# Group 6's output steps given turns of their own, engine by engine, in an eight-core cross-attention and experts kernel

## The chip, the cores and the metric

The kernel runs on the 8 cores of one Trainium2 chip (two dies of four cores). Each core computes 128 of the 1024 tokens; nothing is exchanged between cores. The metric is the device time of the slowest core in microseconds. The kernel before took 376.07 us, the median of three runs (375.71 to 376.76).

## The reference, cut to what matters

Four residual steps are applied to x (1024 tokens of 128): a linear layer with the mean of the context, a layer of 8 experts, a cross-attention, and a second layer of 8 routed experts with one shared. The change touches the attention alone:

```python
Q, K, V = proj(layernorm(x), Wq, bq), proj(ctx, Wk, bk), proj(ctx, Wv, bv)   # 16 heads of 64; ctx has 6404 keys
scores = einsum('bhqd,bhkd->bhqk', Q, K) / sqrt(64)
attn = softmax(scores, axis=-1)
context = einsum('bhqk,bhkd->bhqd', attn, V)
x = x + einsum('bse,de->bsd', heads_joined(context), Wo)
```

## The kernel before, in words

**Groups, steps, turns.** The attention takes two heads at a time: 8 groups (`GROUPS`), numbered 0 to 7. A group's 6404 keys are 51 tiles of 128, worked through in 13 steps (`STEPS`) of four tiles, the last of three. So there are 104 steps (`TOTAL`), numbered through: step 103 is the last of group 7, step 90 the last of group 6. The queries are multiplied with Wq and Wk beforehand, and Wv with Wo, so that the scores and the weighing work on the context itself.

**One step on five engines.** TensorE makes a step's scores (lines 737 to 741) in three products of half-width parts; ScalarE copies them from PSUM to a ring of 23 slots in SBUF (`evacuate_whole`, line 855); VectorE takes the running maximum (line 1010). When a group's maximum is known it is turned, reduced, and spread over the keys, and VectorE subtracts it from every step of the group (`subtract_shift`, line 1052); ScalarE raises the step to its exponential (`raise_step`, line 865); GpSimd works out the low part that the high 16 bits leave, the "rest" (`rest`, line 953); and TensorE weighs the context with both parts (`weigh`, lines 763 to 765: 24 matmuls for a step of four tiles, 18 for one of three), adding into one PSUM bank for each group. Four late steps (93, 96, 99 and 102) are raised twice by ScalarE (line 864, into a PSUM bank that scores no longer need), and their rest is taken by VectorE (`rest_late`, line 1057) instead of GpSimd.

**The order is written out by hand.** Every engine runs the same loop over turns t, 0 to 124 (`TURNS`), and in turn t does its part of different steps: from group 2 on, scores of step t, subtraction of step t - 15 (`SHIFT_LAG`), exponential and rest of step t - 16 (`EXP_LAG`), weighing of step t - 21 (`WEIGH_LAGS`). From turn 104 on no scores are left. The engines aren't in step with each other: a turn is a place in an engine's program, not a time, and semaphores hold an engine where it needs another's work. What stands later in an engine's program can't pass what waits.

**A group's output.** When a group's 13 steps are weighed, six output steps follow: VectorE takes the reciprocal of the summed weights (`invert`, line 1064, waits for the group's last weighing); ScalarE scales the two heads by it (`scale_output`, line 880); TensorE turns them (`turn_output`, line 784); ScalarE copies the turned block from PSUM (`take_weighted`, line 887); TensorE multiplies it with the folded value weights (`output`, line 791); VectorE adds the product to x (`add_output`, line 1071). `groups_out` says in which turn a group has a given step: a base turn, (g + 1) * 13 + the weighing's lag, and an offset for each step (`SCALE_AT`, `TURN_OUT_AT`, `TAKE_AT`, `OUT_AT`, `ADD_AT`). For group 6 (`GROUPS - 2`) the base turn is 112, and `PUT_OFF = 4` is added to all its offsets: reciprocal and scaling in turn 116, turning and copy in 118, product and adding in 119. Group 7's output comes after the loop and is done by VectorE instead of ScalarE (lines 1108 to 1117).

**Where in a turn they stand.** On VectorE the reciprocal stands ahead of the turn's subtraction, the adding behind the subtraction and the late rest. On ScalarE the scaling and the copy stand behind the turn's exponential. On TensorE the turning and the product stand ahead of the turn's weighing. So group 6's scaling stands between exps 100 and 101 on ScalarE, its copy between exps 102 and 103; on TensorE the turning is ahead of weighing 97, the product ahead of weighing 98.

**The queues beside.** SP waits until the last score is made and then loads the last layer's gate and down weights into the freed region (`on_sync`, line 680); GpSimd takes four gate rests behind its last rest (line 964). After the loop the last layer begins with a layer norm of x and 9 experts (line 1158 on).

Of the kernel before, what the change touches and what calls it, by code (L numbers as in the profile page):

```python
# [28 lines left out]
GROUPS = HEADS // PAIR  # L29
# [3 lines left out]
STEPS = -(-UNITS // 2)  # L33
# [10 lines left out]

TURN_AT, SHIFT_AT, DIAGONAL_AT, SPREAD_AT = 1, 1, 1, 2

SCALE_AT, TURN_OUT_AT, TAKE_AT, OUT_AT, ADD_AT = 0, 2, 2, 3, 3

PUT_OFF = 4

LATE_RESTS = [TOTAL - STEPS + s for s in (2, 5, 8, 11)]

# [35 lines left out]
def place(t):  # L88
    return divmod(t, STEPS)


def weigh_lag(g):
    return WEIGH_LAGS[min(g, len(WEIGH_LAGS) - 1)]


def weighed_at(t):
    return [w for w in range(max(0, t - WEIGH_LAGS[-1]), min(TOTAL, t)) if w + weigh_lag(place(w)[0]) == t]


def groups_out(t, after):  # L100

    return [g for g in range(GROUPS - 1) if (g + 1) * STEPS + weigh_lag(g) + after + (PUT_OFF if g == GROUPS - 2 else 0) == t]


TURNS = TOTAL + WEIGH_LAGS[-1]
# [498 lines left out]
def attention(nc, ctx, psum, x, ident, eps, ident16, ones, ones16, ops, aw, first, experts):  # L604
# [62 lines left out]
    def units_of(s):  # L667
        return min(2, UNITS - 2 * s)
# [14 lines left out]
    def on_tensor(pe):  # L683
# [121 lines left out]
        for t in range(TURNS):  # L805
            ended, since = place(t)
            turns = 1 <= ended <= GROUPS and since == TURN_AT
            spreads = 1 <= ended <= GROUPS and since == (LAST_SPREAD_AT if ended == GROUPS else SPREAD_AT)
            if t < TOTAL:
                for i in range(units_of(place(t)[1])):  # L810
                    scores(t, i)
                if t == 0:
                    make_key_bias(1)
                if t in QUERY_AT:
                    query(QUERY_AT[t])
                if t == QUERY_BK_AT:
                    query_bk_out()
                if turns:
                    turn_maxima(ended - 1)
                if t in FOLD_AT:  # L820
                    pe.wait_ge(aw.values_loaded, 32)
                    fold_values(FOLD_AT[t])
                if t == VALUE_BIAS_AT:
                    value_bias_out()
            for g in groups_out(t, TURN_OUT_AT):
                turn_output(g)
            for g in groups_out(t, OUT_AT):
                output(g)
            for w in weighed_at(t):
                for i in range(units_of(place(w)[1])):  # L830
                    weigh(w, i)
            if t >= TOTAL and turns:
                turn_maxima(ended - 1)
            if spreads:
                spread_shift(ended - 1)
# [4 lines left out]
    def on_scalar(act):  # L840
        def evacuate(t, i):
            s = place(t)[1]
            u, w = unit_at(t, i), unit_tiles(2 * s + i) * ROWS
            act.wait_ge(score_full, u + 1)
            if i == 0 and t >= SLOTS:
                act.wait_ge(pv_done, t - SLOTS + 1)
            nc.scalar.activation(slot(t)[:, i * BANK:i * BANK + w], bank(u)[:, 0:w], ACT.Copy).then_inc(evacuated, 1)  # L847

        def evacuate_whole(t):
            s = place(t)[1]  # L850
            w = step_tiles(s) * ROWS
            act.wait_ge(score_full, units_by(t))
            if t >= SLOTS:
                act.wait_ge(pv_done, t - SLOTS + 1)
            nc.scalar.activation(slot(t)[:, 0:w], score_ps[t % 2][:, 0:w], ACT.Copy).then_inc(evacuated, units_of(s))  # L855

        def raise_step(t):
            w = step_tiles(place(t)[1]) * ROWS
            act.wait_ge(shift_done, t + 1)
            if t in LATE_RESTS:  # L860
                late = LATE_RESTS.index(t)
                if late >= 2:
                    act.wait_ge(late_rest, late - 1)
                nc.scalar.activation(score_ps[late % 2][:, 0:w], slot(t)[:, 0:w], ACT.Exp, scale=EXP_SCALE)
            nc.scalar.activation(slot(t)[:, 0:w], slot(t)[:, 0:w], ACT.Exp, scale=EXP_SCALE).then_inc(exp_done, 1)  # L865

        def make_diagonal(g):
            act.wait_ge(rows_ready, g + 1)
            if g:
                act.wait_ge(shift_full, g)  # L870
            for j in range(PAIR):
                last = nc.scalar.activation(diagonal[:, j * TOK:(j + 1) * TOK], ident[:], ACT.Copy, scale=row_shift[:, j:j + 1])
            last.then_inc(diagonal_ready, 1)

        def scale_output(g):
            act.wait_ge(inverted, g + 1)
            if g:
                act.wait_ge(out_turned, g)
            for j in range(PAIR):
                last = nc.scalar.activation(scaled[:, j * D:(j + 1) * D], pv(g)[:, j * ROWS:j * ROWS + D], ACT.Copy, scale=inverse[:, j:j + 1])  # L880
            last.then_inc(scaled_ready, 1)

        def take_weighted(g):
            act.wait_ge(out_turned, g + 1)
            if g:
                act.wait_ge(out_full, g)
            nc.scalar.activation(weighted[:], turned_ps(g), ACT.Copy).then_inc(weighted_ready, 1)

        def take_high(p):
            act.wait_ge(query_full, p + 1)  # L890
            act.wait_ge(key_bias_taken, 2 if p else 1)
            for i in range(2):
                h = 2 * p + i
                last = nc.scalar.activation(ops.q_h[:, h * TOK:(h + 1) * TOK], query_ps(p)[:, i * TOK:(i + 1) * TOK], ACT.Identity,
                                            bias=key_bias[:, h:h + 1])
            last.then_inc(q_high, 1)

        def take_folded(half):
            for i in range(2):
                act.wait_ge(folded_values[i], half + 1)  # L900
                heads = slice(half * 8 * D, (half + 1) * 8 * D)
                nc.scalar.activation(ops.value_out[:, heads].rearrange("p (n two d) -> p n two d", two=2, d=D)[:, :, i, :],
                                     fold_ps[i].rearrange("p (n d) -> p n d", d=D), ACT.Copy).then_inc(fold_taken, 1)

        ln2.scalar(act)
        nc.scalar.activation(ops.table_warmer[:, 2:3], ones[:, 0:1], ACT.Exp)
        take_high(0)

        for t in range(TURNS):
            if t < WHOLE_FROM:  # L910
                evacuate(t, 0)
                if units_of(place(t)[1]) > 1:
                    evacuate(t, 1)
                if t in QUERY_AT:
                    take_high(QUERY_AT[t])
            elif t < TOTAL:
                evacuate_whole(t)
            if t - 1 in FOLD_AT:
                take_folded(FOLD_AT[t - 1])
            r = t - EXP_LAG  # L920
            if 0 <= r < TOTAL:
                raise_step(r)
            ended, since = place(t)
            if 1 <= ended <= GROUPS and since == DIAGONAL_AT:
                make_diagonal(ended - 1)
            for g in groups_out(t, SCALE_AT):
                scale_output(g)
            for g in groups_out(t, TAKE_AT):
                take_weighted(g)

        nc.scalar.activation(ops.table_warmer[:, 3:4], ones[:, 0:1], ACT.Sqrt)
# [35 lines left out]
    def on_vector(dve):  # L967
# [107 lines left out]
        take_low(0)  # L1075

        for t in range(TURNS):
            for g in groups_out(t, 0):
                invert(g)
            ended, since = place(t)  # L1080
            if 1 <= ended <= GROUPS and since == SHIFT_AT:
                make_shift(ended - 1)
            if t < TOTAL and place(t)[1] == STEPS - 1:
                last_maximum(t)
            elif t < WHOLE_FROM:
                for i in range(units_of(place(t)[1])):
                    maximum(t, i)
                if t == 0:
                    take_key_bias(1)
                if t in QUERY_AT:  # L1090
                    take_low(QUERY_AT[t])
                if t == QUERY_BK_AT:
                    take_query_bk()
            elif t < TOTAL:
                maximum_whole(t)
            if t == VALUE_BIAS_AT:
                dve.wait_ge(bias_full, 1)
                nc.vector.tensor_tensor(x[:], x[:], value_bias_ps, ALU.add).then_inc(bias_added, 1)
            b = t - SHIFT_LAG
            if 0 <= b < TOTAL:  # L1100
                subtract_shift(b)
            if b in LATE_REST_AT:
                rest_late(LATE_REST_AT[b])
            for g in groups_out(t, ADD_AT):
                add_output(g)

        g = GROUPS - 1
# [248 lines left out]
```

## Time and profile before

| | |
|---|---|
| median of three runs | 376.07 us (375.71 to 376.76) |
| span of the profiled execution, slowest core | 373.5 us (cores 371.0 to 373.5) |
| TensorE busy | 353.6 us, 95% |
| VectorE / ScalarE / GpSimd busy | 298.9 / 260.0 / 242.8 us |
| DMA | 21.04 MB, mean 56 GB/s |

The profiled execution was recorded on all eight cores; its span is the time from a core's first instruction to its last. What lies around the span (launch and end) isn't in the profile; the median of the three runs is 2.57 us above the span, their lowest and highest 2.2 and 3.3. The page shows the slowest core, core 4; the views can be asked of every core. A timeline row gives start, duration, engine, line, operation, tiles and shape, count, and in brackets the idle time of the engine ahead of it with what ended it.

### The profile page before, as it was taken

How to read it: one execution, taken by the hardware profiler on the slowest of the kernel's cores; microseconds unless marked ns; L12 is line 12 of the kernel's file. 1: busy time of each engine (PE TensorE's matmuls, PEld its weight loads, DVE VectorE, ACT ScalarE, POOL GpSimd, SP SyncE). 2: the span in 40 equal slices, each digit the busy share in tenths (PEclk: the TensorE clock that was granted, in tenths of full speed). 3: DMA queues.
4: the chain of work that ended last, by engine and by line, in shares of the span. 5: the costliest groups of instructions: out<-in, count | busy, mean ns of one | idle time of the engine just before them, and what ended most of it. 6: DMA issues, size and time to landing. Idle time of an engine off the chain costs nothing.

```text
span 373.5 us, 10598 instructions; the slowest of 8 cores (371.0 to 373.5 us)
## 1 busy us (share of the span) xinstructions
PE 353.6 (95%) x4541; PEld 331.6 (89%) x4541; DVE 298.9 (80%) x415; ACT 260.0 (70%) x353; POOL 242.8 (65%) x160
## 2 busy tenths in 40 slices
PE   2999999989999999999999999999999999958997
PEld 1989899879999899989999999999999999958897
DVE  4742489889999898989898989998898889961643
ACT  3575689688788777877776878777777866880321
POOL 3545597068677677878787778667766768983500
PEclk9999999999999999999999999999999999979999
DMA  7999704300000000000000000000000019300000
GB/s 193 300 328 333 270 2 136 118 3 2 2 2 3 2 2 2 2 3 0 2 2 2 3 2 2 2 3 2 2 2 2 2 51 348 115 0 2 2 2 9
DMA packets 5296, 21.04 MB, mean 56 GB/s; under 512 B 873, under 2 KB 1282, under 8 KB 4866
## 3 DMA queue, kind: packets, MB, share of 16 engines
q1 hardware_dynamic: 5250, 20.37, 16.8%
q8 instruction: 36, 0.59, 0.7%
q14 instruction: 10, 0.08, 0.1%
HBM read 20.30 MB, written 0.07 MB: 55 GB/s over the span
## 4 chain that ended last, share of the span: by engine, by line
PE 77%; DVE 10%; ACT 4%; DMA 3%; issue 2%; SPq 2%; DVEq 0%; ACTq 0%
PE psum L737 11%; PE psum L741 11%; PE psum L738 11%; PE psum L763 10%; PE psum L765 10%; PE psum L764 10%; DVE score_ring L1052 5%; DMA score_ring<-in_up 3%; PE psum L1204 2%; PE psum L509 2%; PE psum L496 2%; ACT score_ring L855 1%; DVE running_max L1010 1%; PE psum L131 1%; PE psum L791 1%
## 5 line engine op out<-in xcount | busy, mean ns | idle before, releaser
L953 POOL TENSOR_TENSOR score_ring<-score_ring 128x1024 f16<-128x1024 f32 (+1 forms) x100 | 186.1, 1865 | 77.8 <-ACT score_ring L865 77.5
L763 PE MATMUL psum<-ctx_h,score_ring 128*128 128x129 f16 x816 | 145.0, 222 | 0.4 <-POOL score_ring L953 0.3
L765 PE MATMUL psum<-ctx_h,score_ring 128*128 128x129 f16 x816 | 145.0, 221 | 0.0
L764 PE MATMUL psum<-ctx_l,score_ring 128*128 128x128 f16 x816 | 144.9, 220 | 0.0
L1052 DVE TENSOR_TENSOR score_ring<-score_ring,psum 128x1024 f32<-128x1024 f32 (+1 forms) x104 | 123.0, 1190 | 0.5 <-PE psum L779 0.5
L855 ACT ACTIVATE score_ring<-psum 128x1024 f32<-128x1024 f32 (+1 forms) x91 | 91.7, 1007 | 42.7 <-issue 27.2
L865 ACT ACTIVATE score_ring<-score_ring 128x1024 f32<-128x1024 f32 (+1 forms) x104 | 107.4, 1037 | 15.3 <-DVE score_ring L1052 14.2
L737 PE MATMUL psum<-region 128*128 128x256 f16 x408 | 111.3, 273 | 1.6 <-DVE running_max L1010 1.3
L741 PE MATMUL psum<-region 128*128 128x256 f16 x408 | 111.2, 273 | 0.2 <-DVE region L980 0.2
L738 PE MATMUL psum<-region 128*128 128x256 f16 x408 | 111.2, 273 | 0.0
L1010 DVE TENSOR_TENSOR running_max<-psum,running_max 128x1024 f32<-128x1024 f32 x77 | 94.1, 1222 | 19.7 <-ACT score_ring L855 16.4
L764 PEld LDWEIGHTS psum<-ctx_l,score_ring 128*128 128x128 bf16 x816 | 80.8, 99 | 1.0
L763 PEld LDWEIGHTS psum<-ctx_h,score_ring 128*128 128x128 bf16 x816 | 80.3, 98 | 1.5 <-ACT score_ring L865 0.5
L765 PEld LDWEIGHTS psum<-ctx_h,score_ring 128*128 128x128 f16 x816 | 80.2, 98 | 0.0
L737 PEld LDWEIGHTS psum<-region 128*128 128x128 f16 x408 | 40.1, 98 | 7.1 <-DVE running_max L1010 2.6
L741 PEld LDWEIGHTS psum<-region 128*128 128x128 f16 x408 | 39.9, 98 | 5.1 <-DVE region L980 0.5
L738 PEld LDWEIGHTS psum<-region 128*128 128x128 f16 x408 | 39.9, 98 | 3.6
L847 ACT ACTIVATE score_ring<-psum 128x512 f32<-128x512 f32 (+1 forms) x26 | 15.2, 589 | 4.2 <-PE psum L741 3.3
L405 POOL TENSOR_TENSOR region<-score_ring,region 128x896 f16<-128x896 f32 (+2 forms) x8 | 13.7, 1737 | 6.1 <-ACT region L418 5.3
L131 PE MATMUL psum<-ones 128*128 128x128 bf16 x229 | 16.2, 235 | 0.0
L1224 ACT ACTIVATE score_ring<-psum 128x512 f32<-128x512 f32 x9 | 5.4, 597 | 15.0 <-PE psum L1195 15.0
L999 DVE TENSOR_TENSOR running_max<-psum,running_max 128x512 f32<-128x512 f32 x22 | 14.6, 689 | 1.4 <-ACT score_ring L847 1.4
(170 smaller groups left out, 365.0 us busy)
## 6 DMA issues: line engine op xcount, KB each, us to landing
ctx_raw<-in_up SPq DMA_DIRECT2D x1, 2304.0 KB, 9.0
region<-in_gate SPq DMA_DIRECT2D x1, 2304.0 KB, 9.8
region<-in_down SPq DMA_DIRECT2D x1, 2304.0 KB, 15.8
score_ring<-in_ctxT SPq DMA_DIRECT2D x5, 448.0 KB, 6.9
score_ring<-in_up SPq DMA_DIRECT2D x4, 512.0 KB, 15.3
score_ring<-in_down SPq DMA_DIRECT2D x4, 512.0 KB, 16.4
ctx_raw<-in_ctx_tiles SPq DMA_DIRECT2D x5, 384.0 KB, 17.5
ctx_raw<-in_ctx_tiles SPq DMA_DIRECT2D x3, 448.0 KB, 17.7
```

The costliest lines, as they stand in the source:

```text
L131: nc.tensor.matmul(bank[:, 0:P], ones16[:], ones16[:], start=True, stop=True)
L737: nc.tensor.matmul(out, ops.ctxT_h[:, keys], ops.q_h[:, q], start=True, stop=False)
L738: nc.tensor.matmul(out, ops.ctxT_l[:, keys], ops.q_h[:, q], start=False, stop=False)
L741: last = nc.tensor.matmul(out, ops.ctxT_h[:, keys], ops.q_l[:, q], start=False, stop=True)
L763: nc.tensor.matmul(out, high(t)[:, p], ops.ctx_h[:, tile, 0:AUG], start=begin, stop=False, skip_group_check=True)
L764: nc.tensor.matmul(out[:, 0:D], high(t)[:, p], ops.ctx_l[:, tile, :], start=False, stop=False, skip_group_check=True)
L765: last = nc.tensor.matmul(out, low(t)[:, p], ops.ctx_h[:, tile, 0:AUG], start=False, stop=end, skip_group_check=True)
L855: nc.scalar.activation(slot(t)[:, 0:w], score_ps[t % 2][:, 0:w], ACT.Copy).then_inc(evacuated, units_of(s))
L865: nc.scalar.activation(slot(t)[:, 0:w], slot(t)[:, 0:w], ACT.Exp, scale=EXP_SCALE).then_inc(exp_done, 1)
L953: nc.gpsimd.tensor_tensor(low(t)[:, 0:w], slot(t)[:, 0:w], high(t)[:, 0:w], ALU.subtract).then_inc(rest_done, 1)
L1010: nc.vector.tensor_tensor(running, scores, running, ALU.max).then_inc(max_done, units_of(s))
L1052: nc.vector.tensor_tensor(by_tile, by_tile, spread(g).unsqueeze(1).to_broadcast([P, n, ROWS]), ALU.subtract).then_inc(shift_done, 1)
```

## The change

Instead of one offset added to all of group 6's output steps, each step has its own. Groups 0 to 5 keep their turns. Group 6's reciprocal and scaling go from turn 116 to 112, its copy from 118 to 114, its turning from 118 to 116; its product and its adding stay in turn 119. On ScalarE the scaling then stands between exps 96 and 97 and the copy between exps 98 and 99; on VectorE the reciprocal stands ahead of subtraction 97; on TensorE the turning stands ahead of weighing 95.

```diff
--- before.py
+++ after.py
@@ -44,9 +44,11 @@
 
 TURN_AT, SHIFT_AT, DIAGONAL_AT, SPREAD_AT = 1, 1, 1, 2
 
-SCALE_AT, TURN_OUT_AT, TAKE_AT, OUT_AT, ADD_AT = 0, 2, 2, 3, 3
-
-PUT_OFF = 4
+
+OUTPUT_AT = {"invert": 0, "scale": 0, "turn": 2, "take": 2, "output": 3, "add": 3}
+
+
+LAST_BUT_ONE_AT = {"invert": 0, "scale": 0, "turn": 4, "take": 2, "output": 7, "add": 7}
 
 LATE_RESTS = [TOTAL - STEPS + s for s in (2, 5, 8, 11)]
 
@@ -97,9 +99,9 @@
     return [w for w in range(max(0, t - WEIGH_LAGS[-1]), min(TOTAL, t)) if w + weigh_lag(place(w)[0]) == t]
 
 
-def groups_out(t, after):
-
-    return [g for g in range(GROUPS - 1) if (g + 1) * STEPS + weigh_lag(g) + after + (PUT_OFF if g == GROUPS - 2 else 0) == t]
+def groups_out(t, what):
+    at = lambda g: (LAST_BUT_ONE_AT if g == GROUPS - 2 else OUTPUT_AT)[what]
+    return [g for g in range(GROUPS - 1) if (g + 1) * STEPS + weigh_lag(g) + at(g) == t]
 
 
 TURNS = TOTAL + WEIGH_LAGS[-1]
@@ -822,9 +824,9 @@
                     fold_values(FOLD_AT[t])
                 if t == VALUE_BIAS_AT:
                     value_bias_out()
-            for g in groups_out(t, TURN_OUT_AT):
+            for g in groups_out(t, "turn"):
                 turn_output(g)
-            for g in groups_out(t, OUT_AT):
+            for g in groups_out(t, "output"):
                 output(g)
             for w in weighed_at(t):
                 for i in range(units_of(place(w)[1])):
@@ -923,9 +925,9 @@
             ended, since = place(t)
             if 1 <= ended <= GROUPS and since == DIAGONAL_AT:
                 make_diagonal(ended - 1)
-            for g in groups_out(t, SCALE_AT):
+            for g in groups_out(t, "scale"):
                 scale_output(g)
-            for g in groups_out(t, TAKE_AT):
+            for g in groups_out(t, "take"):
                 take_weighted(g)
 
         nc.scalar.activation(ops.table_warmer[:, 3:4], ones[:, 0:1], ACT.Sqrt)
@@ -1075,7 +1077,7 @@
         take_low(0)
 
         for t in range(TURNS):
-            for g in groups_out(t, 0):
+            for g in groups_out(t, "invert"):
                 invert(g)
             ended, since = place(t)
             if 1 <= ended <= GROUPS and since == SHIFT_AT:
@@ -1101,7 +1103,7 @@
                 subtract_shift(b)
             if b in LATE_REST_AT:
                 rest_late(LATE_REST_AT[b])
-            for g in groups_out(t, ADD_AT):
+            for g in groups_out(t, "add"):
                 add_output(g)
 
         g = GROUPS - 1
```

## Rows read from the trace of the kernel before

**Rows 1.** The page's 40 slices: TensorE's busy tenths and its granted clock.
```profile
PE   2999999989999999999999999999999999958997
...
PEclk9999999999999999999999999999999999979999
```

**Rows 2.** The view of cores: span and mean granted clock.
```profile
core 3: 372.8 us, clock 1.000
core 4: 373.5 us, clock 0.991
...
core 7: 371.9 us, clock 1.000
```

**Rows 3.** Stretches of core 4: busy us and count by engine, granted clock, DMA.
```profile
326.00:330.00 4.00, 1.60 (x27) 1.42 (x25) 4.00 (x5) 4.00 (x6) 3.13 (x3) 1.00 0.00 0
330.00:333.00 3.00, 1.66 (x24) 1.40 (x21) 1.79 (x3) 2.78 (x5) 2.74 (x2) 0.63 0.00 0
333.00:338.00 5.00, 5.00 (x45) 4.94 (x46) 1.24 (x2) 2.10 (x3) 4.31 (x4) 0.54 0.00 0
```

**Rows 4.** One stretch of core 3, same columns.
```profile
330.00:333.00 3.00, 1.80 (x26) 1.61 (x26) 3.00 (x3) 2.77 (x5) 2.38 (x2) 1.00 0.00 0
```

**Rows 5.** Timeline of TensorE, core 3, 328.2 to 335.6 us.
```profile
328.49 0.22 PE L765 MATMUL psum<-ctx_h,score_ring 128*128 128x129 f16 x1
...
331.11 0.44 PE L784 MATMUL psum<-ident,scaled 128*128 128x128 f32 x2 [2.39 <-ACT scaled L880]
...
331.38 0.22 PE L763 MATMUL psum<-ctx_h,score_ring 128*128 128x129 f16 x1
...
332.68 0.22 PE L765 MATMUL psum<-ctx_h,score_ring 128*128 128x129 f16 x1
...
334.56 0.71 PE L791 MATMUL psum<-value_out,weighted 128*128 128x128 f32 x4 [1.66 <-ACT weighted L887]
```

**Rows 6.** Timeline of TensorE, core 4, 319 to 327 us.
```profile
320.13 0.22 PE L763 MATMUL psum<-ctx_h,score_ring 128*128 128x129 f16 x1 [0.34 <-POOL score_ring L953]
...
326.86 0.22 PE L765 MATMUL psum<-ctx_h,score_ring 128*128 128x129 f16 x1
```

**Rows 7.** Timeline of VectorE, core 4, 320 to 344 us.
```profile
320.10 3.46 DVE L1052 TENSOR_TENSOR score_ring<-score_ring,psum 128x1024 f32<-128x1024 f32 x3
...
326.97 0.17 DVE L1064 RECIPROCAL inverse_sums<-psum 128x2 f32<-128x2 f32 x1
...
327.05 1.21 DVE L1052 TENSOR_TENSOR score_ring<-score_ring,psum 128x1024 f32<-128x1024 f32 x1
...
332.64 1.31 DVE L1057 TENSOR_TENSOR score_ring<-psum,score_ring 128x1024 f16<-128x1024 f32 x1 [1.21 <-ACT score_ring L865]
...
343.72 0.17 DVE L1064 RECIPROCAL inverse_sums<-psum 128x2 f32<-128x2 f32 x1 [9.24 <-PE psum L765]
```

**Rows 8.** Timeline of ScalarE, core 4, 322 to 333 us.
```profile
322.30 2.94 ACT L865 ACTIVATE score_ring<-score_ring 128x1024 f32<-128x1024 f32 x3
...
325.97 1.03 ACT L864 ACTIVATE psum<-score_ring 128x1024 f32<-128x1024 f32 x1 [0.73 <-DVE score_ring L1052]
...
328.82 0.60 ACT L880 ACTIVATE scaled<-psum,inverse_sums 128x128 f32<-128x128 f32 x2
...
329.33 1.05 ACT L865 ACTIVATE score_ring<-score_ring 128x1024 f32<-128x1024 f32 x1
...
330.60 1.03 ACT L864 ACTIVATE psum<-score_ring 128x1024 f32<-128x1024 f32 x1 [0.22 <-DVE score_ring L1052]
...
332.51 0.36 ACT L887 ACTIVATE weighted<-psum 128x256 f32<-128x256 f32 x1
```

**Rows 9.** Timeline of GpSimd, core 4, 324 to 335 us.
```profile
324.37 3.75 POOL L953 TENSOR_TENSOR score_ring<-score_ring 128x1024 f16<-128x1024 f32 x2 [0.68 <-ACT score_ring L865]
...
329.00 3.75 POOL L953 TENSOR_TENSOR score_ring<-score_ring 128x1024 f16<-128x1024 f32 x2 [0.87 <-ACT score_ring L865]
...
333.69 1.47 POOL L953 TENSOR_TENSOR score_ring<-score_ring 128x768 f16<-128x768 f32 x1 [0.94 <-ACT score_ring L865]
```

## The prediction

> **What bounds the kernel now.** I began with the page's slices, 40 of 9.34 us each: TensorE's row has a 9 nearly everywhere, and the one deep dip, a 5, stands in slice 36 (326.8 to 336.1 us), with the only dip of its clock's row in the same slice [rows 1]. There the scores are done and the last weighings run. So the question is what those weighings wait for. The view of cores comes second: the metric is the slowest core, and the cores end for two reasons. Core 4 is last at 373.5 us and had a mean clock of 0.991; core 3 ends at 372.8 with the full clock, because all of its work runs some 1.6 us later from the start on; the next core with a full clock, core 7, ends at 371.9 [rows 2].
>
> The view of stretches shows what the clock did. On core 4 TensorE is busy for only 1.60 of the 4.00 us from 326 to 330; then the granted clock is 0.63 and 0.54 in the next two stretches, that is mostly the lower level of 1.2 GHz, and the weighings run there at half pace [rows 3]. Core 3 has holes too, 1.80 of 3.00 us busy from 330 to 333, but keeps 1.00, that is 2.4 GHz [rows 4]. Of the eight cores, 0, 1, 4 and 5 show such a fall; on each it comes after the first hole, and no core shows one anywhere else before the last layer ends.
>
> The timeline of TensorE on core 3 names the holes [rows 5]. The last matmul of step 96's weighing starts at 328.49, and the next thing is the turn of group 6's output (L784) at 331.11, which waited for ScalarE's scaling (L880). Then comes step 97's weighing, last matmul at 332.68, and then group 6's product (L791) at 334.56, which waited for ScalarE's copy (L887). Both are output steps of a group whose own weighing had long ended; TensorE has weighings behind them in its program that can't pass.
>
> **What the change removes.** A weighing's matmuls start 56.6 ns apart: 119 intervals lie between 320.13 and 326.86 on core 4, which is steps 92 to 96 at 24 matmuls each [rows 6]. So a full step is 1.36 us and the last one, of 18 matmuls, 1.02 us. On core 3 the first hole is 331.11 less (328.49 + 0.06) = 2.56 us, the second 334.56 less (332.68 + 0.06) = 1.82 us; the view prints 2.39 and 1.66 since it lets a matmul's modelled end overlap. Sum: **4.38 us**. The turn itself (0.27 us until the next matmul [rows 5]) and the product (about 0.5 us) are in both kernels. All of the gain hangs on one question: is everything that the weighings need ready earlier than TensorE then comes to it? I followed this, in core 4's times, which are core 3's less 1.62.
>
> **The moved steps, engine by engine.** *VectorE.* The reciprocal moves from ahead of the subtraction of step 101 to ahead of that of step 97. It costs 0.08 us in the queue (326.97 to 327.05). It waits for step 90's weighing. TensorE began step 92 at 320.13 after a wait of 0.34 [rows 6], and step 91 takes 1.36, so step 90 was done by 318.4. VectorE comes to the new place when the first of the three subtractions that start at 320.10 ends, at 321.25 [rows 7]. Slack 2.8 us: no new wait. Queued behind it are subtractions 97 to 100 and one late rest, each 0.08 us later; from step 101 on the place that it left makes up for it.
>
> *ScalarE.* The scaling takes 0.51 us of the queue (328.82 to the next start at 329.33) and moves ahead of exp 97; the copy (0.27 us until the exp behind it) moves from ahead of exp 103 to ahead of the two exps of step 99 [rows 8]. The three exps that start at 322.30 are steps 96, 97 and 98, 0.97 us apart. New order: exp 96 at 322.30, scaling at 323.27, done at 323.87; exp 97 at 323.78, exp 98 at 324.75, copy at 325.72, first exp of step 99 at 326.05. In the trace that one starts at 325.97 after waiting 0.73 us for VectorE. So the two moved steps fill an idle stretch of 0.73 us with 0.78 us of work; that idle stretch is the cover, and without it 0.78 us would be pushed through every exp behind. After that exp 99 and 100 run as before, 101 is 0.4 us earlier (the scaling is gone from there), and step 102's first exp still starts at 330.60, since VectorE's subtraction 102 sets it.
>
> *GpSimd.* It works out the rests, some 1.87 us each, behind the exps. Rests 97 and 98 (324.37, two in 3.75) come 0.5 us later: done at 326.75 and 328.62. Rests 100 and 101 start at 329.05 instead of 329.00, done at 332.8; rest 103 about 0.3 us earlier, done at 334.9 [rows 9]. The late rests on VectorE keep their times: that of 99 follows subtraction 101 (327.05, 1.21 us) and takes 1.2, done at 329.4; that of 102 (332.64, 1.31 us) is done at 333.9 [rows 7].
>
> *TensorE.* Steps 92 to 94 run from 320.13 to 324.20. The turn now stands there and needs the scaling, done at 323.87: slack 0.33. Then 95 at 324.48, 96 at 325.84, 97 at 327.19 (rest 97: slack 0.4), product at 328.55 (copy done at 326.1: slack 2.4), 98 at 329.05 (0.4), 99 at 330.4 (late rest at 329.4: 1.0), 100 at 331.8 (0.8), 101 at 333.1 (rest 101: 0.3), 102 at 334.5 (0.6), 103 at 335.8 (0.9), end at 336.85, and group 7's reciprocal at 337.05. The product and the adding stay at their turns. No DMA is issued or passed by any moved step, and SP's queue is not touched; GpSimd's four gate rests behind rest 103 come 0.3 us earlier and are far ahead of their use.
>
> **The sum.** In the trace group 7's reciprocal starts at 343.72 on core 4 [rows 7] instead of at 337.05, so core 4 gains 6.7 us: the two holes, and the 2.3 us that the low clock cost on top. The end follows 29.8 us behind that reciprocal, all of it one chain through the last layer, which moves as a whole. Core 4 would end at 366.8, core 3 at 372.8 - 4.4 = 368.4, core 7 at 367.5. The slowest is then core 3, **368.4 us of span**, 5.1 less than 373.5. The time of the profiled execution is its span and what lies around it; the three runs' median, 376.07, is 2.57 above the span, and I keep that. That gives **371.0 us**, 1.3% faster.
>
> *Low bound:* if in the timed runs the slowest core is one like core 4, the gain is 6.7 us, 369.4. *High bound:* the price of the scaling's and the rests' thin slacks, which the trace of before can't show. From below it is nothing (the rests keep 0.3 us); from above, take GpSimd 1.5 us later than I worked out, the price of nearly one more rest: TensorE would end 1.2 us later and the time is 372.2.
>
> **A rule against it.** In the trace step 101's subtraction (327.05, 1.21 us) ended at 328.26, and its exp started only behind the scaling, at 329.33 [rows 7, 8]: ScalarE keeps to its program's order though data lies ready. The Trainium skill (TensorE: Matmul & The Clock Gate, section "Architectural detail: the array is 16× 32×32, not 1× 128×128") states that the queues of ScalarE and VectorE are strictly first in, first out. By that rule the copy, placed two turns before TensorE's turning in number, would hold up every exp behind it until TensorE gets there. By the times worked out above TensorE is there first and the sum is unchanged; by the rule with a late TensorE it is the fourth rival.
>
> **Rivals.**
> 1. *One hole stays.* The copy is late and the product still waits: the first hole alone goes, 2.56 us on core 3, time 372.8. Against it: the copy has 2.4 us to spare. Chance 0.04.
> 2. *GpSimd becomes the bound.* Rests 97, 98 and 101 have 0.3 to 0.4 us; if GpSimd slips by 1.5 us, 372.2. Against it: with the rests at the times of the old trace (103 done at 335.16 [rows 9]) TensorE could still end at 336.2. Chance 0.08.
> 3. *The clock still falls on a late core*, with smaller holes or for a reason that I can't see. Price: core 4's 2.3 us on core 3, time 373.3. Against it: every fall came after the holes. Chance 0.08.
> 4. *Slower: the copy blocks ScalarE.* It stands ahead of exps 99 to 103. ScalarE reaches it at 325.72 and TensorE's turn is done at about 324.65, so it costs nothing until the turn is 1.07 us late; from there each us pushes the exps, the late rests and the last weighings one for one. At 6.2 us late the gain of 5.1 is eaten, at 7.3 the kernel is slower by 0.3%. A clock at the lower level from step 87 to 94 would do it: core 4's 45 matmuls in 5.00 us [rows 3] are 0.11 us each, twice the pace, so the seven full steps and the one of 18 matmuls take 10.5 us more, and the time is 371.0 + 10.5 - 1.1 = 380.4. Against it: full pace up to 326.86 [rows 6]. Chance 0.06, half of it within the bound.
> That the change doesn't do what it says is excluded by the arithmetic of turns: groups 0 to 5 keep their places, and group 6's move as described.
>
> **The numbers.** Forecast 0.74, rivals 0.04, 0.08, 0.08 and 0.06. A measurement of this kernel tells about 0.3%, 1.1 us, from no change. Faster than that: all but rival 4, 0.94; within it 0.03; slower 0.03. The range, 369.6 to 373.0, runs from near core 4's gain to rivals 1 and 2; some of the low end, rival 3 and rival 4 are left out.
>
> **What would show it.** Right: the turn and the product show no idle time before them; the scaling stands between exps 96 and 97, with the 0.73 us wait before step 99 gone; TensorE's clock is 1.00 through the last weighings on all cores; group 7's reciprocal starts near 337 on a core with core 4's start; core 3, or whichever core starts latest, is the slowest. Wrong: an idle stretch on ScalarE ahead of the copy, released by L784; a wait of a weighing for L953 of over 0.5 us; VectorE idle before the reciprocal of group 6; a granted clock near 0.5 anywhere before the last layer.

## The result, and the profile after

The changed kernel took **370.06 us** (median of four runs, 369.71 to 370.63) beside 375.89 for the kernel before; the ratio is 0.9849 with a 95% interval of 0.9829 to 0.9868. The forecast was 371.0, in a range of 369.6 to 373.0. A later series gave 370.76 beside 376.57, ratio 0.9840 (0.9816 to 0.9865). In four executions of all those told of here the cores of a die, or of both, ran at a clearly lower clock and the time was 22 to 56 us longer; no time or ratio here counts them.

The lines of the changed kernel stand two further on (L784 is L786, L791 is L793, L880 is L882, L887 is L889, L953 is L955, L1052 is L1054, L1064 is L1066). First the page's slices, TensorE and its clock:

```profile
PE   3979999989999999999999999999999999998997
...
PEclk9989999999999999999999999999999999999999
```

The dip of slice 36 [rows 1] is gone from both rows; the one dip of the clock that is left, an 8 in slice 3, lies in the first two layers, ahead of the attention; the page shows core 2. The view of cores:

```profile
core 2: 368.8 us, clock 0.995
core 3: 367.0 us, clock 1.000
core 4: 367.2 us, clock 1.000
```

Core 4, last before, ends 6.3 us earlier; core 3, which started late in the execution before, does not here [rows 2]. Core 2 is last now, at 368.8: it begins the attention 1.7 us later than core 4, as core 3 did before. Its mean clock of 0.995 comes from that dip. There TensorE of core 2 waited 2.45 us for a DMA (`in_wk`, the loading of Wk), and the clock was then at 0.52; its row, then two stretches:

```profile
21.23 2.95 PE L453 MATMUL psum<-score_ring 64*128 64x129 f32 x24 [2.45 <-DMA score_ring<-in_wk]
```

```profile
18.00:21.00 3.00, 0.71 (x6) 0.53 (x6) 1.28 (x5) 0.31 (x2) 0.00 (x0) 1.00 1.04 401
21.00:24.00 3.00, 2.77 (x24) 2.66 (x24) 0.00 (x0) 0.88 (x2) 0.77 (x4) 0.52 0.96 193
```

The wait and the dip stand ahead of the late start; how much of the 1.7 us they make is not shown (core 3 before was as late with its clock at 1.00). In all rows of stretches the columns are the busy us of TensorE, its weight loads, VectorE, ScalarE and GpSimd, then the clock. Stretches of core 4, which answer to [rows 3]:

```profile
326.00:330.00 4.00, 4.00 (x70) 3.99 (x68) 4.00 (x5) 4.00 (x6) 3.59 (x3) 1.00 0.02 4
330.00:333.00 3.00, 3.00 (x57) 3.00 (x55) 1.88 (x2) 2.29 (x4) 3.00 (x2) 1.00 0.03 5
333.00:338.00 5.00, 4.44 (x79) 4.26 (x76) 2.00 (x4) 2.28 (x4) 4.36 (x5) 1.00 0.00 0
```

TensorE is busy for all of 326 to 333, where it was for 1.60 of 4.00 and 1.66 of 3.00 us, and the clock stays 1.00. In the timeline of TensorE on this core the last row with a wait before the end of group 7's weighing is the start of step 92's, which stands in [rows 6] too:

```profile
320.58 0.22 PE L765 MATMUL psum<-ctx_h,score_ring 128*128 128x129 f16 x1 [0.34 <-POOL score_ring L955]
```

The next row with an idle time is group 7's own turn, at 338.16. The turn and the product of group 6 run without a wait. ScalarE on core 4, to be held against [rows 8]:

```profile
322.72 1.04 ACT L867 ACTIVATE score_ring<-score_ring 128x1024 f32<-128x1024 f32 x1
323.67 0.61 ACT L882 ACTIVATE scaled<-psum,inverse_sums 128x128 f32<-128x128 f32 x2
324.17 2.00 ACT L867 ACTIVATE score_ring<-score_ring 128x1024 f32<-128x1024 f32 x2
326.07 0.38 ACT L889 ACTIVATE weighted<-psum 128x256 f32<-128x256 f32 x1
326.44 1.03 ACT L866 ACTIVATE psum<-score_ring 128x1024 f32<-128x1024 f32 x1
...
331.05 1.03 ACT L866 ACTIVATE psum<-score_ring 128x1024 f32<-128x1024 f32 x1 [0.71 <-DVE score_ring L1054]
```

The scaling stands between exps 96 and 97, the copy between exps 98 and 99, and the 0.73 us of waiting ahead of step 99's first exp is gone: the moved steps fill it. VectorE, against [rows 7], with both reciprocals, and GpSimd, against [rows 9]:

```profile
321.64 0.16 DVE L1066 RECIPROCAL inverse_sums<-psum 128x2 f32<-128x2 f32 x1
321.72 2.33 DVE L1054 TENSOR_TENSOR score_ring<-score_ring,psum 128x1024 f32<-128x1024 f32 x2
...
337.47 0.17 DVE L1066 RECIPROCAL inverse_sums<-psum 128x2 f32<-128x2 f32 x1 [2.88 <-PE psum L767]
```

```profile
325.31 3.75 POOL L955 TENSOR_TENSOR score_ring<-score_ring 128x1024 f16<-128x1024 f32 x2 [1.17 <-ACT score_ring L867]
329.47 3.75 POOL L955 TENSOR_TENSOR score_ring<-score_ring 128x1024 f16<-128x1024 f32 x2 [0.41 <-ACT score_ring L867]
333.87 1.47 POOL L955 TENSOR_TENSOR score_ring<-score_ring 128x768 f16<-128x768 f32 x1 [0.64 <-ACT score_ring L867]
```

Group 6's reciprocal starts with no idle time before it. From step 92's first matmul (320.58) to group 7's reciprocal (337.47) are **16.89 us**. Before it was 23.59 on core 4 (320.13 to 343.72) and 21.35 to 21.37 on the four cores whose clock held. I use this distance for the experiments, as it leaves out how long a core took to come to step 92, counted from its own first instruction. In the changed kernel it is 16.89 on all eight cores.

### The profile page after: what moved, and what is told of

Read it like the earlier page. It is cut to its first block, busy times and chain, and to the rows that moved or that the text cites. A ratio compares the mean times of both kernels' runs of the same rounds, so it can differ in the third digit from the quotient of the medians.

```text
span 368.8 us, 10598 instructions; the slowest of 8 cores (366.6 to 368.8 us)
## 1 busy us (share of the span) xinstructions
PE 351.4 (95%) x4541; PEld 329.6 (89%) x4541; DVE 299.0 (81%) x415; ACT 260.0 (70%) x353; POOL 242.7 (66%) x160
## 4 chain that ended last, share of the span: by engine, by line
PE 80%; DVE 5%; ACT 4%; DMA 4%; POOL 2%; issue 2%; SPq 1%; DVEq 0%; ACTq 0%
PE psum L739 11%; PE psum L765 11%; PE psum L743 11%; PE psum L740 11%; PE psum L767 11%; PE psum L766 11%; DMA score_ring<-in_wk 4%; POOL score_ring L955 2%; PE psum L1206 2%; PE psum L511 2%; ACT score_ring L857 1%; DVE running_max L1012 1%; PE psum L133 1%; DVE score_ring L1054 1%; PE psum L498 1%
## 5 line engine op out<-in xcount | busy, mean ns | idle before, releaser
L955 POOL TENSOR_TENSOR score_ring<-score_ring 128x1024 f16<-128x1024 f32 (+1 forms) x100 | 186.0, 1864 | 77.6 <-ACT score_ring L867 77.3
L765 PE MATMUL psum<-ctx_h,score_ring 128*128 128x129 f16 x816 | 143.1, 221 | 0.4 <-POOL score_ring L955 0.3
L767 PE MATMUL psum<-ctx_h,score_ring 128*128 128x129 f16 x816 | 143.2, 220 | 0.0
L766 PE MATMUL psum<-ctx_l,score_ring 128*128 128x128 f16 x816 | 143.1, 218 | 0.0
L1054 DVE TENSOR_TENSOR score_ring<-score_ring,psum 128x1024 f32<-128x1024 f32 (+1 forms) x104 | 123.1, 1191 | 0.5 <-PE psum L781 0.5
```

The lines of the kernel that those rows point to most:

```text
L765: nc.tensor.matmul(out, high(t)[:, p], ops.ctx_h[:, tile, 0:AUG], start=begin, stop=False, skip_group_check=True)
L766: nc.tensor.matmul(out[:, 0:D], high(t)[:, p], ops.ctx_l[:, tile, :], start=False, stop=False, skip_group_check=True)
L767: last = nc.tensor.matmul(out, low(t)[:, p], ops.ctx_h[:, tile, 0:AUG], start=False, stop=end, skip_group_check=True)
L955: nc.gpsimd.tensor_tensor(low(t)[:, 0:w], slot(t)[:, 0:w], high(t)[:, 0:w], ALU.subtract).then_inc(rest_done, 1)
L1054: nc.vector.tensor_tensor(by_tile, by_tile, spread(g).unsqueeze(1).to_broadcast([P, n, ROWS]), ALU.subtract).then_inc(shift_done, 1)
```

## The experiments

My theory: the whole gain is TensorE's two holes and the clock that falls after them, and it takes all of the moved steps in the right order, since TensorE and ScalarE each wait in program order. Each kernel ran beside the kernel before on its chip: the copy put back, the holes filled, the turn three turns later and all at the other groups' turns in a first series, where the kernel before took 376.85 us (28 runs); the others in the later one, where it took 376.57 and the changed kernel 370.76.

**Copy put back alone.** In the table of group 6's turns:

```diff
-"turn": 4, "take": 2, "output": 7
+"turn": 4, "take": 6, "output": 7
```

> The changed kernel with the copy of group 6 put back to turn 118, behind exp 102. My theory: TensorE's program is the same and stops at the product until the copy, which ScalarE can't start before exp 102 ends, 12.4 us after step 92's weighing begins. So one hole of about 4.3 us takes the place of the two, the wait before the turn is gone, group 7's reciprocal comes 21.3 us behind the start of step 92 on a core with the full clock, as it did before (against 16.9 in the changed kernel), and the time is about that of the kernel before, 374 to 376.5 us, later on cores whose clock falls. Rival, each hole has its own share of the gain: the first stays closed, 2.6 us of the gain are kept, about 373 us, and the reciprocal comes 18.7 us behind step 92.

Measured: 377.65 us, ratio 1.0026 (1.0002 to 1.005). Core 0, in order: the last weighing matmul ahead of TensorE's product and the product, ScalarE around the copy, the stretches, VectorE's last reciprocal:

```profile
328.90 0.22 PE L767 MATMUL psum<-ctx_h,score_ring 128*128 128x129 f16 x1
333.36 1.22 PE L793 MATMUL psum<-value_out,weighted 128*128 128x128 f32 x4 [4.24 <-ACT weighted L889]
```

```profile
332.00 1.04 ACT L867 ACTIVATE score_ring<-score_ring 128x1024 f32<-128x1024 f32 x1
332.95 0.36 ACT L889 ACTIVATE weighted<-psum 128x256 f32<-128x256 f32 x1
```

```profile
326.00:330.00 4.00, 3.12 (x56) 2.94 (x52) 4.00 (x5) 3.75 (x5) 3.60 (x3) 1.00 0.00 0
330.00:333.00 3.00, 0.00 (x0) 0.00 (x0) 1.87 (x2) 2.30 (x4) 3.00 (x2) 0.72 0.00 0
333.00:338.00 5.00, 4.64 (x38) 4.57 (x39) 1.59 (x2) 2.53 (x5) 4.10 (x5) 0.50 0.00 0
338.00:344.00 6.00, 6.00 (x107) 5.96 (x104) 0.00 (x0) 0.00 (x0) 1.58 (x2) 0.99 0.01 3
```

```profile
344.18 0.17 DVE L1066 RECIPROCAL inverse_sums<-psum 128x2 f32<-128x2 f32 x1 [9.27 <-PE psum L767]
```

The first hole is closed, and TensorE idles 4.24 us at the product instead, until the copy behind exp 102 at 332.95. From 0.06 us behind the last matmul's start to the product the hole is 4.40 us, which added to 16.89 gives the expected 21.3. The rival is out: no part of the gain is kept. The distance is 22.9 to 23.6 us, and the time above the expected 374 to 376.5, since the clock now fell on all eight cores (0.72 and 0.50 in the rows above; in all ten runs every core's mean clock is 0.995 or less); I had that only as a possibility.

**Holes filled, nothing moved.** The kernel before with spare matmuls that nothing reads:

```diff
 for g in groups_out(t, TURN_OUT_AT):
+    if g == GROUPS - 2:
+        keep_warm(nc, side(g), ones16, 40)
     turn_output(g)
 for g in groups_out(t, OUT_AT):
+    if g == GROUPS - 2:
+        keep_warm(nc, pv(g), ones16, 27)
     output(g)
```

> The kernel before, with 40 spare matmuls of ones ahead of group 6's turn and 27 ahead of its product, some 2.3 and 1.5 us of TensorE work that nothing reads, in the two holes. My theory: the fall of the clock on some cores comes from the idle holes; with them filled every core keeps 1.00 through the last weighings, the reciprocal of group 7 comes 21.3 us behind step 92's start on all eight cores (before: 21.2 to 21.4 with the full clock, 23.6 on core 4), and the time falls by the clock's part alone, to 373.5 to 375 us. Rival, the clock falls for another reason (load, die): cores at 23 us or more remain and the time is that of the kernel before, 375.9.

Measured: 375.49 us, ratio 0.9973 (0.9951 to 0.9995). TensorE on core 4, then its stretches:

```profile
327.41 2.40 PE L131 MATMUL psum<-ones 128*128 128x128 bf16 x40
329.91 0.44 PE L784 MATMUL psum<-ident,scaled 128*128 128x128 f32 x2
...
331.55 1.67 PE L131 MATMUL psum<-ones 128*128 128x128 bf16 x27
333.39 0.71 PE L791 MATMUL psum<-value_out,weighted 128*128 128x128 f32 x4 [0.17 <-ACT weighted L891]
```

```profile
326.00:330.00 4.00, 3.89 (x69) 3.72 (x67) 4.00 (x6) 3.60 (x6) 3.15 (x3) 1.00 0.02 4
330.00:333.00 3.00, 3.00 (x53) 2.99 (x53) 1.89 (x2) 2.75 (x4) 3.00 (x2) 1.00 0.02 5
333.00:338.00 5.00, 4.83 (x80) 4.64 (x78) 1.48 (x2) 2.55 (x5) 4.03 (x5) 1.00 0.00 0
```

The clock is 1.00 on all eight cores and the distance 21.33 to 21.38 on each. So the fall comes from the idle time. Its share of the time is 0.27% by the ratio, 1.0 us, with an interval of 0.2 to 1.8 us; the medians differ by 1.4. The time itself lies just above the expected 373.5 to 375. In three of the ten runs, the three slowest, five core records out of 80 still have a mean clock of 0.991 to 0.995 (139 of 224 for the kernel before); in which layers is not on record.

**Turn three turns later.** The copy stays where the change puts it:

```diff
-"turn": 4, "take": 2, "output": 7, "add": 7
+"turn": 7, "take": 2, "output": 8, "add": 8
```

> The changed kernel with TensorE's turn of group 6 three turns later, ahead of step 98's weighing, and its product and adding one turn later; the copy stays ahead of exp 99 on ScalarE. My theory: ScalarE stands at the copy until TensorE has turned, about 2.9 us, with the exps of 99 to 103, two late rests and the last rests pushed behind it; the reciprocal of group 7 comes 19 to 20 us behind step 92's start instead of 16.9, time 372 to 373.3 us. Rival, the slack behind the copy takes it: 17.2 us or less and 370 to 370.6.

Measured: 373.52 us, ratio 0.9915 (0.9890 to 0.9940), just above the expected 372 to 373.3; distance 19.70 to 19.72 on all cores. ScalarE, VectorE, then TensorE, on core 4:

```profile
325.43 2.00 ACT L867 ACTIVATE score_ring<-score_ring 128x1024 f32<-128x1024 f32 x2
330.40 0.39 ACT L889 ACTIVATE weighted<-psum 128x256 f32<-128x256 f32 x1 [2.97 <-PE psum L786]
330.68 1.02 ACT L866 ACTIVATE psum<-score_ring 128x1024 f32<-128x1024 f32 x1
```

```profile
326.46 3.47 DVE L1054 TENSOR_TENSOR score_ring<-score_ring,psum 128x1024 f32<-128x1024 f32 x3
332.71 1.30 DVE L1059 TENSOR_TENSOR score_ring<-psum,score_ring 128x1024 f16<-128x1024 f32 x1 [2.78 <-ACT score_ring L867]
...
341.53 0.17 DVE L1066 RECIPROCAL inverse_sums<-psum 128x2 f32<-128x2 f32 x1 [2.86 <-PE psum L767]
```

```profile
334.16 0.22 PE L765 MATMUL psum<-ctx_h,score_ring 128*128 128x129 f16 x1 [1.68 <-DVE score_ring L1059]
```

ScalarE stands idle for 2.97 us at the copy, released by the turn; the exps behind it are late, and so VectorE waits 2.78 us for exp 99 before its late rest, and TensorE 1.68 us for that rest. **Turn alone put back** (4 to 6) is the same at half the size:

> The changed kernel with TensorE's turn of group 6 alone put back to turn 118, ahead of step 97's weighing, where it stood before. My theory: the copy then holds ScalarE until TensorE has turned, 1.5 us, and all behind is pushed, less the slack of the weighings; the reciprocal of group 7 comes 18.0 to 18.5 us behind step 92's start instead of 16.9 (the turn one step later gave 19.7), time 1.1 to 1.6 us over the changed kernel. Rival, a turn can wait as long as the copy is early enough for the product: 16.9 to 17.2 us.

Measured: distance 18.34 to 18.36; ScalarE on core 4:

```profile
324.45 2.00 ACT L867 ACTIVATE score_ring<-score_ring 128x1024 f32<-128x1024 f32 x2
328.06 0.39 ACT L889 ACTIVATE weighted<-psum 128x256 f32<-128x256 f32 x1 [1.60 <-PE psum L786]
```

The wait is 1.60 us, and 1.46 of it come out at the end. The time, 372.94 us, ratio 0.9897 (0.9869 to 0.9925), is 2.18 above the changed kernel's and not 1.1 to 1.6: in the profiled run core 5 came to step 92 some 3 us later than most and was last (ahead of the attention its TensorE had waited 1.98 us for the DMA of Wk, and its clock then fell to 0.50); the median over all cores and runs is 369.2 against 367.7, 1.5 us.

**Scaling two turns later** (`"scale": 0` to `2`, ahead of the copy):

> The changed kernel with ScalarE's scaling of group 6 two turns later, behind exp 98 and right ahead of the copy; the reciprocal and TensorE's turn stay. My theory: TensorE comes to the turn 4.1 us after step 92's start and the scaling is done only at 5.7, so a hole of 1.5 to 1.7 us comes back before the turn, and the copy holds ScalarE some 0.5 us; reciprocal of group 7 at 18.4 to 18.7 us behind step 92, time 1.5 to 2 us over the changed kernel, with the clock at 1.00. Rival, the slack in the weighings behind takes most of the hole: 17.5 us or less.

Measured: distance 18.51 to 18.55. The last weighing matmul ahead of TensorE's turn and the turn, core 4:

```profile
324.51 0.22 PE L767 MATMUL psum<-ctx_h,score_ring 128*128 128x129 f16 x1
326.17 0.44 PE L786 MATMUL psum<-ident,scaled 128*128 128x128 f32 x2 [1.44 <-ACT scaled L882]
```

The hole is back, 1.60 us from 0.06 us behind the last matmul's start to the turn (the view prints 1.44), and the distance grows by as much, 1.64; it is as expected on every core. The time, 374.04 us, ratio 0.9931 (0.9904 to 0.9957), is 3.3 above and not 1.5 to 2: in the profiled run core 0 came to step 92 at 323.33, some 2.4 us late (its TensorE had waited 1.76 us for the DMA of Wk, and the clock stood at 0.60 from 24 to 27 us), and in all four runs the slowest core has a mean clock of 0.991 to 0.995; the median over cores is 369.3, 1.6 above the changed kernel's.

**All of group 6 at the other groups' turns.**

```diff
-"turn": 4, "take": 2, "output": 7, "add": 7
+"turn": 2, "take": 2, "output": 3, "add": 3
```

> The changed kernel with group 6's turn, copy, product and adding at the turns that groups 0 to 5 have (114, 114, 115, 115), so that TensorE's turn stands ahead of step 93. My theory: the scaling is done only 3.7 us after step 92's start, TensorE comes to the turn after 1.4, so it idles some 2.4 us there and 0.6 at the product, and the weighings behind shift by it: reciprocal of group 7 at about 20 us behind step 92, time 372.5 to 374 where the clock stays. Rival, the early hole is made up because the weighings then wait less for the rests: no later than 17.5 us and 370 to 371.

Measured: 374.35 us, ratio 0.9943 (0.9923 to 0.9963). TensorE on core 3, where the clock held, then two stretches of core 0, where it didn't:

```profile
324.49 0.44 PE L786 MATMUL psum<-ident,scaled 128*128 128x128 f32 x2 [2.25 <-ACT scaled L882]
...
326.66 0.71 PE L793 MATMUL psum<-value_out,weighted 128*128 128x128 f32 x4 [0.36 <-ACT weighted L889]
```

```profile
320.00:326.00 6.00, 3.42 (x46) 3.04 (x44) 6.00 (x7) 5.28 (x8) 4.82 (x4) 0.90 0.44 143
326.00:330.00 4.00, 4.00 (x49) 3.99 (x48) 3.25 (x4) 3.91 (x5) 3.60 (x3) 0.72 0.00 0
```

Holes of 2.25 and 0.36 us, distance 19.9 on cores 3 and 7; on the other six the clock fell and it is 20.86 to 21.05. The time lies just above what I expected with a clock that stays. The early hole is not made up.

**The changed kernel again**, beside the last two:

> The changed kernel as it is, beside the others on their chip. Reciprocal of group 7 at 16.9 us behind the start of step 92's weighing on every core, clock 1.00 there, and 1.3 to 1.7% faster than the kernel before; a rival by which the first four runs were luck gives under 1%.

Measured: 370.76 us, ratio 0.9840 (0.9816 to 0.9865); distance 16.89 or 16.90 on seven cores and 17.16 on core 2.

## Why the prediction was right, and where it was off

**What bounds the kernel: right.** The two holes were the cost, and the clock's fall came from them: with the holes filled it held on all cores of the profiled execution.

**The holes: right in place, 2% small.** I had 4.38 us; on cores with the full clock the distance fell from 21.37 to 16.89, which is 4.48.

**The moved steps: right.** Core 4 was 0.45 us later this time (step 92 at 320.58 for 320.13). With that added, the forecast was: scaling 323.72, copy 326.17, step 99's first exp 326.50, rest 97 at 325.33, rests 100 and 103 at 329.50 and 333.85, last reciprocal 337.50. The trace has 323.67, 326.07, 326.44, 325.31, 329.47, 333.87 and 337.47. The thin slacks, 0.3 to 0.4 us, all held. One of the signs that the prediction gave for being wrong did appear, a clock near 0.5 ahead of the last layer: the 0.52 on core 2. It stands ahead of the attention, behind the wait for a DMA, where the change moves nothing.

**The sum: a term was mis-sized.** I put 2.57 us around the span, the median of the runs less the span of one profiled execution. All runs of these kernels that list their spans have 1.73 to 1.91 us there. By that the profiled execution took about 375.3 us, less than the median of 376.07, and 0.77 us of the ordinary scatter of the slowest core went into my forecast as if it were fixed. With 1.8 the same sum gives 368.4 + 1.8 = 370.2; measured was 370.06. That it comes so near is partly luck: 368.4 rests on how late core 3 was in one execution, and the slowest cores of the four runs lie at 367.9 to 368.8.

**The clock's share was small for the same reason.** In the one execution the end moved from a core with a fallen clock to a late one with the full clock, which left the clock 0.7 us of the 5.1. Filling the holes alone gave 1.0 to 1.4 us. In the 28 runs of the kernel before in the first series, 139 of 224 core records have a mean clock under 1.00, with a median span of 373.7; the other 85 have 372.1. The parts now add up within what these runs can tell: 4.5 for the holes and 1.0 to 1.4 for the clock, 5.5 to 5.9; measured 5.8. That core 3 would be last was the accident of one execution; that the core which comes latest to step 92 is last held, and it was core 2.

**The rivals.** The first was mis-priced. I took a late copy to leave one hole of 1.82 us and 372.8 us; with the copy alone put back, TensorE comes to the product earlier, waits 4.40 us, and the time is 377.65, with the fallen clock in it. A hole ahead of a step that is late for a reason of its own isn't removed by removing the hole ahead of it. The second and third didn't happen. The fourth, the copy that blocks ScalarE, has the price that I gave it: from 1.07 us of lateness on, one for one. The turn put back by two steps of 1.36 us is 2.7 us late, which gives 1.6 (measured 1.46); by three, 4.1 late, 3.0 (measured 2.82). With the turn three turns later, step 99's subtraction, the first of the three that start at 326.46, was done at about 327.6, but its exp started at 330.68, behind the copy that had waited 2.97 us. By the Trainium skill (TensorE: Matmul & The Clock Gate, section "Architectural detail: the array is 16× 32×32, not 1× 128×128") ScalarE's queue is strictly first in, first out; the trace agrees. The change pays because its turn stands just ahead of the point where the copy would begin to wait, and its scaling just ahead of where TensorE would.

## What to carry to other kernels

Where engines run hand-ordered programs, a short step between two of them belongs where both come past it at about the same time; turn numbers mislead, so work out each engine's time at each place from the trace, with the slack on both sides of every hand-over. Move the steps of such a chain together: here one left late cost about a third of the 4.48 us (the turn by two turns 1.46, the scaling by two turns 1.64) or all of them (the copy). What the reciprocal left late would cost was not tested. Take what lies around the span, and who the slowest core is, from several executions.

## What was not expected of the hardware

How often the clock fell with the idle time before: after two holes of 2.4 and 1.7 us on four of eight cores, after one of 4.24 us on all eight, after one of 2.25 us on six of eight, after one of 1.44 us on none at that place (idle times as the views print them, one profiled execution each). The clock went from 2.4 to 1.2 GHz: whole stretches stand at 0.50. It fell ahead of the attention too, on single cores behind waits of 1.76, 1.98 and 2.45 us for a DMA. The same kernel shows it on other cores in other executions, and in the profiled execution before, where it fell it cost a core between nothing (core 0, distance 21.37) and 2.2 us (core 4, 23.59). When a core comes to step 92, counted from its own first instruction, differs by 1 to 4 us between the cores of one execution, which is why the times of four or five runs told less than the distance inside one trace.
